# Banks of PSUM in tiles 1 to 14 of a gated-linear-attention kernel: three in turn for the projections and two for the heads' output, in place of four and one

## The chip, the cores and the metric

The kernel runs on all 8 cores of one Trainium2 chip, each with its own sequence of the batch and without any exchange between them. The metric is the device time in microseconds (us) of the slowest core. Below, PE is TensorE, DVE is VectorE, ACT is ScalarE, POOL is GpSimd and SP is the queue of SyncE.

## What is computed

Each core takes one sequence x of 4096 tokens by 1024 features through one layer, cut here to what matters:

```python
q = heads(x @ Wq) * dk**-0.5; k = heads(x @ Wk); v = heads(x @ Wv)   # 4 heads, dk 256, dv 512
gk = heads(log_sigmoid(x @ gk_w1 @ gk_w2 + gk_b2) / 16)
S  = S * exp(gk_t) + k_t (outer) v_t;   o_t = q_t @ S                # scan over tokens
o  = o * rsqrt(mean(o*o) + eps) * g_norm_w * silu(x @ Wg)            # per head
x  = layernorm(x + o @ Wo)
xr, xk = mixes of x_t and x_(t-1)
x  = layernorm(x + sigmoid(xr @ Wr.T) * (relu(xk @ Wk.T)**2 @ Wv.T))
```

The change lies in the first half: projections, scan and gate.

## The kernel before

The 4096 tokens are 16 tiles of 256; a tile is two chunks (c = 0, 1) of 128 tokens, and with four heads (h = 0 to 3) it has eight slots n = 0 to 7. Tile 0 has a schedule of its own, tiles 1 to 14 share one loop, and tile 15 (LAST) is mixed with the first output product. Then a second phase, with other uses of the banks, does the output product and the feed-forward part of all tiles.

In slot n of tile i, the PE executes in this order, which is written out by hand:

- two projection units of the NEXT tile: `v_unit` in slots 0 to 3 (line 513, 8 matmuls of 512 columns), `k_unit` in slots 4 and 5 and `q_unit` in slots 6 and 7 (line 533, 16 matmuls of 256 columns). Between the two, in slots 0 and 4, come the `scores` of the chunk (line 555). In slot 0 two `gate_product`s (line 503, two short matmuls each) stand before the first unit and two before the second;
- `scan_out` (lines 567 and 573, three matmuls), which makes one head's output o;
- `scan_state` (line 587, two matmuls), in banks 6 and 7;
- `g_unit` (line 513 with WG), the output gate's projection for the next slot's head. In slot 7 it is that of the next tile's first head.

Each result occupies one of PSUM's eight banks until its reader is done. Projections and gate products take banks from a ring `P`: a unit takes the bank that is next in turn, and the PE waits until the reader of that bank's former content has signalled. Heads' outputs take theirs from a ring `O`. `Ring.take` returns the bank and the event that frees it:

```python
    def take(self, freed_by):
        n = self.k % len(self.banks)
        before, self.freed[n] = self.freed[n], freed_by
        self.k += 1
        return self.banks[n], before
```

Bank 4 (`SC`) holds scores, bank 5 (`OB`) heads' output.

The readers: ACT reads gate products (`u_part`, line 838, Exp), v units (`v_out`, line 866, a cast), g units (`silu`, line 873) and squares each head's output (`square_o`, line 883). DVE reads k units (line 1082), q units (line 1095), and in `gate` (line 1146) each head's output, whose bank is free after that. ACT works in program order, too: in slot 0 the four `u_part`s come around the first `v_out`, then `square_o`, then `ln_part`; in slot 3 the five activations of `exps` (lines 851, 853, 857) stand between `square_o` and the `silu` of the g unit of chunk 1's first head. The functions Exp/Ln and Silu need different tables, so a table load precedes each change between them.

At the end of tile 0 the ring P has three banks (0, 1, 2) and O has two (5 and 3). In the kernel before, they are then made into four and one.

Of the kernel before, what the change touches and what calls it, by code (L numbers as in the profile page):

```python
# [89 lines left out]
def build(tb_, known):  # L90
# [25 lines left out]
    with ExitStack() as ES:  # L116
# [84 lines left out]
        SC, OB, DB = 4, 5, (6, 7)  # L201
# [12 lines left out]
        def slots(i):  # L214

            if i == 0:
                return [(0, 0), (0, 1), (1, 0), (0, 2), (1, 1), (0, 3), (1, 2), (1, 3)]
            return [(c, h) for c in range(2) for h in range(4)]
# [254 lines left out]
        def _(t):  # L473
            P = Ring([0, 1, 2, 3])
            O = Ring([OB])
# [31 lines left out]
            def token_unit(kind, i, c, g, W, freed):  # L507
                b, before = P.take((freed, i, c, g))
                place[kind, i, c, g] = b
                if before:  # L510
                    t.wait_ge(*at(*before))
                for k in range(8):
                    mm = t.matmul(bank(b), XB[i % 3][:, k * 256 + c * 128:k * 256 + c * 128 + 128],  # L513
                                  W[:, g * 4096 + k * 512:g * 4096 + (k + 1) * 512], start=(k == 0), stop=(k == 7))
                return mm
# [4 lines left out]
            def g_unit(i, c, h):  # L520
                if i == 0 and c == 0:
                    t.wait_ge(*at("wg%d" % h, 0))
                token_unit("g", i, c, h, WG, "ag").then_inc(*did("pg", i, c, h))

            def feature_unit(kind, i, p, W, freed):
                b, before = P.take((freed, i, p))
                place[kind, i, p] = b
                if before:
                    t.wait_ge(*at(*before))
                for e in range(2):  # L530
                    m = 2 * p + e
                    for k in range(8):
                        mm = t.matmul(bank(b, e * 256, e * 256 + 256), W[:, m * 1024 + k * 128:m * 1024 + (k + 1) * 128],  # L533
                                      XB[i % 3][:, k * 256:(k + 1) * 256], start=(k == 0), stop=(k == 7))
                return mm
# [69 lines left out]
            for n in range(4):  # L605
                b, before = P.take(("av", n // 2, n % 2, 0))
                place["v", n // 2, n % 2, 0] = b
                banks.append(b)
            for tile in range(2):
                for kp in range(4):  # L610
# [4 lines left out]
                    for c in range(2):  # L615
                        n = 2 * tile + c
# [54 lines left out]

            b3 = P.freed[P.banks.index(3)]
            P2, O2 = Ring([0, 1, 2]), Ring([OB, 3])
            P2.freed = [P.freed[0], P.freed[1], P.freed[2]]
            O2.freed = [None, b3]
            P, O = P2, O2
# [8 lines left out]
            for n, (c, h) in enumerate(slots(0)):  # L685
                scan_out(0, c, h)
                scan_state(0, c, h)
                for unit in woven.get(n, []):
# [5 lines left out]
                        z_product(2)  # L694
                    else:
                        g_unit(1, 0, 0)
            keep = P.freed + [O.freed[1]]
            order = [P.banks[(P.k + n) % 3] for n in range(3)] + [3]
            P = Ring(order)
            P.freed = [keep[b] for b in order]  # L700
            O, last_o = Ring([OB]), O.freed[0]
            O.freed = [last_o]

            for i in range(1, NT - 1):
                nxt = i + 1
                for n, (c, h) in enumerate(slots(i)):
                    if n == 0:
                        for p in range(2):
                            b, before = P.take(("au", nxt, p))
# [9 lines left out]
                    if n == 0:  # L719
                        for p in range(2, 4):  # L720
                            b, before = P.take(("au", nxt, p))
# [13 lines left out]
                    else:  # L735
                        g_unit(nxt, 0, 0)

            freed = dict(zip(P.banks, P.freed))
            P = Ring([0, 1])
            P.freed = [freed[0], freed[1]]  # L740
            place["w", 0, 0], place["w", 0, 1] = 2, DB[0]
            for n, (c, h) in enumerate(slots(LAST)):
                if n < 2:
# [286 lines left out]
        def _(v):  # L1030
# [57 lines left out]
            def q_out(i, p):  # L1088
                _, Fb = decays(i)
                v.wait_ge(*at("pq", i, p))  # L1090
                if p == 0:
                    v.wait_ge(*at("aem", i, 1))
                    if i >= 2:
                        v.wait_ge(*at("po", i - 2, 1, 3))
                v.tensor_tensor(
                    QF[i % 2][:, :].rearrange("p (c m t) -> p m c t", c=2, m=8)[:, 2 * p:2 * p + 2, :, :],
                    split(place.get(("q", i, p), 0)),
                    Fb[:, p * 512:(p + 1) * 512].rearrange("p (m c t) -> p m c t", m=2, c=2),
                    ALU.mult).then_inc(*did("vq", i, p))
# [292 lines left out]
```

## Time and profile before

| | |
|---|---|
| median of 3 runs | 1440.0 us (1439.02 to 1440.31) |
| the profiled execution | 1440.9 us |
| its span on the slowest core (core 6) | 1439.0 us |
| spans of the eight cores | 1434.8 to 1439.0 us |
| busy on that core | PE 1401.1 us, DVE 873.5, ACT 618.0, POOL 234.5 |
| mean granted TensorE clock | 0.995 to 0.997 of full speed |

The span runs from the first to the last instruction of a core; the program's time has 1.9 us more around it. Busy time is the sum of what an engine executes. A matmul of 512 columns is shown with 379 ns, though in a dense sequence the next begins 216 ns after it, so the start times in the timeline tell more than the PE's busy share.

### The profile page before, as it was taken

The page shows a single profiled execution, that of the slowest core. Times are in us where ns is not written, and L with a number is a line of the kernel's source. Part 1 is how long each engine was busy: PE and PEld are TensorE (multiplying, and loading weights), DVE is VectorE, ACT ScalarE, POOL GpSimd, SP SyncE. Part 2 cuts the span into 40 slices and gives each one's busy share as a digit, 9 for nine tenths or more (in the row PEclk, how much of TensorE's full clock was granted, in tenths as well). Part 3 has the DMA queues.
Part 4 walks back from the last instruction along what each step waited for, and adds up shares of the span by engine and source line. Part 5 has one row for each costly group of instructions (what it writes and reads, how often), then busy time and mean ns, then how long its engine had stood idle before and what let it go on. Part 6 is the DMA issues. An engine that isn't in the chain of part 4 may idle for free.

```text
span 1439.0 us, 25786 instructions; the slowest of 8 cores (1434.8 to 1439.0 us)
## 1 busy us (share of the span) xinstructions
PE 1401.1 (97%) x8320; PEld 789.3 (55%) x8320; DVE 873.5 (61%) x1432; ACT 618.0 (43%) x978; POOL 234.5 (16%) x649
## 2 busy tenths in 40 slices
PE   5999999999999999999999999999999999999996
PEld 2655565565565565566556554555555555555553
DVE  2476676667666666667667674655555555565554
ACT  2536446455455554554644623333333333333332
POOL 2011111111111111111111112222222122222211
PEclk9999999999999999999999999999999999999998
DMA  9972133234134134144112198254555445444411
GB/s 148 172 125 45 45 67 69 43 67 74 37 67 82 30 67 81 31 67 82 38 31 52 47 240 250 64 116 121 101 129 115 110 106 106 105 103 103 103 45 59
DMA packets 157831, 127.39 MB, mean 89 GB/s; under 512 B 135235, under 2 KB 135491, under 8 KB 154374
## 3 DMA queue, kind: packets, MB, share of 16 engines
q1 hardware_dynamic: 151798, 94.16, 27.4%
q0 software_dynamic: 5904, 31.59, 13.9%
q8 instruction: 71, 1.16, 0.3%
q14 instruction: 58, 0.48, 0.1%
HBM read 90.73 MB, written 44.04 MB: 94 GB/s over the span
## 4 chain that ended last, share of the span: by engine, by line
PE 95%; DMA 2%; issue 1%; DVE 1%; ACT 1%; POOL 0%; DVEq 0%; ACTq 0%; POOLq 0%
PE PS L513 30%; PE PS L533 16%; PE PS L597 15%; PE PS L787 8%; PE PS L800 8%; PE PS L813 7%; PE PS L573 4%; PE PS L587 4%; PE PS L567 2%; DMA WV<-wv 2%; PE PS L503 1%; PE PS L555 1%; PE PS L489 0%; DVE U L1129 0%; ACT F L853 0%
## 5 line engine op out<-in xcount | busy, mean ns | idle before, releaser
L1129 DVE SCALAR_TENSOR_TENSOR U<-U,EAC,PS 128x512 f32<-128x512 f32 x240 | 168.6, 744 | 127.1 <-PE PS L587 127.1
L513 PE MATMUL PS<-WG,XB 128*128 128x512 bf16 x1024 | 241.7, 379 | 0.0
L513 PE MATMUL PS<-WV,XB 128*128 128x512 bf16 x992 | 227.9, 381 | 3.2 <-DMA WV<-wv 1.3
L597 PE MATMUL PS<-WO,OT 128*128 128x512 bf16 x1024 | 225.7, 380 | 2.4 <-DVE WO L1154 2.4
L597 PEld LDWEIGHTS PS<-WO,OT 128*128 128x128 bf16 x1024 | 100.2, 98 | 123.7 <-issue 3.9
L513 PEld LDWEIGHTS PS<-WG,XB 128*128 128x128 bf16 x1024 | 99.1, 98 | 119.8 <-issue 3.0
L513 PEld LDWEIGHTS PS<-WV,XB 128*128 128x128 bf16 x992 | 96.3, 98 | 117.4 <-issue 8.6
L883 ACT ACTIVATE OG<-PS 128x512 bf16<-128x512 f32 x128 | 76.3, 596 | 169.4 <-PE PS L573 162.4
L403 POOL TENSOR_SCALAR MSQ<-SSQ 128x1 f32<-128x1 f32 x128 | 24.4, 190 | 745.5 <-ACT OG L883 745.4
L873 ACT ACTIVATE GR<-PS 128x512 bf16<-128x512 f32 x128 | 76.3, 597 | 138.0 <-PE PS L513 135.5
L1146 DVE SCALAR_TENSOR_TENSOR OG<-PS,RSD,GR 128x512 bf16<-128x512 f32 x128 | 96.0, 750 | 59.3 <-POOL RSD L406 56.8
L533 PE MATMUL PS<-XB,WK 128*128 128x256 bf16 x1024 | 118.8, 273 | 0.7 <-ACT V L866 0.7
L533 PE MATMUL PS<-XB,WQ 128*128 128x256 bf16 x1024 | 117.2, 273 | 0.0
L787 PE MATMUL PS<-XK,WKK 128*128 128x256 bf16 x1024 | 114.4, 273 | 0.0
L866 ACT CAST V<-PS 128x512 bf16<-128x512 f32 x128 | 74.4, 586 | 91.3 <-PE PS L513 89.1
L800 PE MATMUL PS<-WR,XR 128*128 128x512 bf16 x512 | 113.1, 379 | 0.0
L813 PE MATMUL PS<-WF,HH 128*128 128x512 bf16 x512 | 113.1, 379 | 0.0
L533 PEld LDWEIGHTS PS<-XB,WQ 128*128 128x128 bf16 x1024 | 100.1, 98 | 17.7
L533 PEld LDWEIGHTS PS<-XB,WK 128*128 128x128 bf16 x1024 | 99.5, 98 | 18.4 <-issue 1.1
L787 PEld LDWEIGHTS PS<-XK,WKK 128*128 128x128 bf16 x1024 | 100.1, 98 | 15.1 <-issue 0.4
L1138 DVE TENSOR_SCALAR SB<-U,EAC 128x512 bf16<-128x512 f32 x248 | 107.7, 476 | 0.0
L998 ACT ACTIVATE RS<-XY 128x1024 f32<-128x1024 f32 x31 | 32.8, 1057 | 158.6 <-DVE XY L1262 139.1
(108 smaller groups left out, 1587.3 us busy)
## 6 DMA issues: line engine op xcount, KB each, us to landing
og<-OG SPq DMA_DIRECT2D x64, 256.0 KB, 2.8
XY<-x SPq DMA_DIRECT2D x16, 1024.0 KB, 6.2
out<-XY SPq DMA_DIRECT2D x31, 512.0 KB, 3.3
XB<-xt POOLq DMA_DIRECT2D x16, 512.0 KB, 5.9
WG<-wg POOLq DMA_DIRECT2D x4, 1024.0 KB, 71.8
wobf<-wo POOLq DMA_DIRECT2D x4, 1024.0 KB, 10.8
WO<-wobf SPq DMA_DIRECT2D x2, 2048.0 KB, 13.6
WV<-wv POOLq DMA_DIRECT2D x3, 1024.0 KB, 28.8
```

The source lines that it names most:

```text
L513: mm = t.matmul(bank(b), XB[i % 3][:, k * 256 + c * 128:k * 256 + c * 128 + 128], W[:, g * 4096 + k * 512:g * 4096 + (k + 1) * 512], start ...
L533: mm = t.matmul(bank(b, e * 256, e * 256 + 256), W[:, m * 1024 + k * 128:m * 1024 + (k + 1) * 128], XB[i % 3][:, k * 256:(k + 1) * 256], s ...
L597: mm = t.matmul(PS[:, b * 512 + n * 512:b * 512 + (n + 1) * 512], OT[j % 2][:, k * 256 + c * 128:k * 256 + c * 128 + 128], WO[:, n * 8192 ...
L787: mm = t.matmul(PS[:, b * 512 + e * 256:b * 512 + (e + 1) * 256], WKK[:, m * 1024 + k * 128:m * 1024 + (k + 1) * 128], XK[j % 2][:, k * 25 ...
L800: mm = t.matmul(PS[:, b * 512 + n * 512:b * 512 + (n + 1) * 512], XR[j % 2][:, k * 256 + c * 128:k * 256 + c * 128 + 128], WR[:, n * 4096 ...
L813: mm = t.matmul(PS[:, b * 512 + n * 512:b * 512 + (n + 1) * 512], HH[j % 2][:, k * 256 + c * 128:k * 256 + c * 128 + 128], WF[:, n * 4096 ...
L866: a.copy(V[i % 2][:, c * 2048 + g * 512:c * 2048 + (g + 1) * 512], bank(place.get(("v", i, c, g), 0))).then_inc(*did("av", i, c, g))
L873: a.activation(gr(i, c, h), bank(place.get(("g", i, c, h), 0)), AF.Silu).then_inc(*did("ag", i, c, h))
L883: a.activation(og(i, c, h), bank(place.get(("o", i, c, h), 0)), AF.Square, accum_out=SSQ[:, k:k + 1]).then_inc(*did("asq", i, c, h))
L1129: v.scalar_tensor_tensor(us, us, EAC[pi % 3][:, m * 2 + pc:m * 2 + pc + 1], bank(DB[e]), ALU.mult, ALU.add).then_inc(*did("vst", i, c, h, e))
L1138: v.tensor_scalar(SB[:, m * 512:(m + 1) * 512], U[:, m * 512:(m + 1) * 512], EAC[i % 3][:, m * 2 + c:m * 2 + c + 1], None, ALU.mult).then_ ...
L1146: v.scalar_tensor_tensor(og(i, c, h), bank(place.get(("o", i, c, h), 0)), RSD[:, k:k + 1], gr(i, c, h), ALU.mult, ALU.mult).then_inc(*did( ...
```

## The change

The six statements that turn the rings of tile 0 (P: banks 0, 1, 2; O: banks 5, 3) into four and one (P: four banks, beginning with the one next in turn, then bank 3; O: bank 5) are left out. The rings of tile 0 are simply used on through tiles 1 to 14. Before tile 15, whose rings are P: 0 and 1, O: 5 in either kernel, the events that free the banks are collected from both rings. No instruction of any engine is added, removed or moved; which bank a matmul writes and a reader reads changes, and which event the PE waits for before it.

```diff
@@ -694,12 +694,6 @@
                         z_product(2)
                     else:
                         g_unit(1, 0, 0)
-            keep = P.freed + [O.freed[1]]
-            order = [P.banks[(P.k + n) % 3] for n in range(3)] + [3]
-            P = Ring(order)
-            P.freed = [keep[b] for b in order]
-            O, last_o = Ring([OB]), O.freed[0]
-            O.freed = [last_o]
 
             for i in range(1, NT - 1):
                 nxt = i + 1
@@ -735,9 +729,11 @@
-            freed = dict(zip(P.banks, P.freed))
+            freed = dict(zip(P.banks + O.banks, P.freed + O.freed))
             P = Ring([0, 1])
             P.freed = [freed[0], freed[1]]
+            O = Ring([OB])
+            O.freed = [freed[OB]]
```

## Rows read from the trace of the kernel before

**Rows 1.** The page, part 4: the chain that ended last, by engine

```profile
PE 95%; DMA 2%; issue 1%; DVE 1%; ACT 1%; POOL 0%; DVEq 0%; ACTq 0%; POOLq 0%
```

**Rows 2.** What TensorE waited for: total us, times, longest us

```profile
PE PS L597 <- DVE WO L1154: 2.4, 1, 2.4
...
PE PS L567 <- DVE OG L1146: 0.6, 1, 0.6
```

**Rows 3.** Timeline of TensorE, slots 0 and 1 of tile 5: start, duration, work

```profile
318.55 1.89 PE L513 MATMUL PS<-WV,XB 128*128 128x512 bf16 x8
320.28 0.61 PE L555 MATMUL PS<-QF,KF 128*128 128x128 bf16 x8
320.72 0.73 PE L503 MATMUL PS<-ZB,GW 128*128 128x256 bf16 x4
321.57 1.89 PE L513 MATMUL PS<-WV,XB 128*128 128x512 bf16 x8
...
330.63 1.89 PE L513 MATMUL PS<-WG,XB 128*128 128x512 bf16 x8
```

**Rows 4.** Timeline of ScalarE in the same slots

```profile
318.43 0.60 ACT L873 ACTIVATE GR<-PS 128x512 bf16<-128x512 f32 x1 [1.53 <-PE PS L513]
...
320.34 1.09 ACT L838 ACTIVATE F<-PS 128x512 f32<-128x512 f32 x2
321.31 0.59 ACT L866 CAST V<-PS 128x512 bf16<-128x512 f32 x1
...
323.55 0.58 ACT L866 CAST V<-PS 128x512 bf16<-128x512 f32 x1 [0.65 <-PE PS L513]
...
328.09 0.60 ACT L873 ACTIVATE GR<-PS 128x512 bf16<-128x512 f32 x1
```

**Rows 5.** Timeline of TensorE, slot 0 of tile 1

```profile
107.23 1.89 PE L513 MATMUL PS<-WV,XB 128*128 128x512 bf16 x8 [0.46 <-ACT GR L873]
...
109.84 1.89 PE L513 MATMUL PS<-WV,XB 128*128 128x512 bf16 x8
```

**Rows 6.** Timeline of ScalarE, slot 0 of tile 1

```profile
106.49 0.60 ACT L873 ACTIVATE GR<-PS 128x512 bf16<-128x512 f32 x1 [2.58 <-PE PS L513]
...
109.37 0.59 ACT L866 CAST V<-PS 128x512 bf16<-128x512 f32 x1
```

**Rows 7.** Timeline of ScalarE, slot 4 of tile 5

```profile
350.50 0.60 ACT L873 ACTIVATE GR<-PS 128x512 bf16<-128x512 f32 x1
```

**Rows 8.** Timeline of TensorE, slots 4 and 5 of tile 5

```profile
349.92 1.89 PE L513 MATMUL PS<-WG,XB 128*128 128x512 bf16 x8
...
355.14 0.38 PE L567 MATMUL PS<-V,PM 128*128 128x512 bf16 x1
```

**Rows 9.** Timeline, slot 4 of tile 14: TensorE

```profile
825.72 1.89 PE L513 MATMUL PS<-WG,XB 128*128 128x512 bf16 x8
```

**Rows 10.** Timeline, slot 4 of tile 14: ScalarE

```profile
826.30 0.60 ACT L873 ACTIVATE GR<-PS 128x512 bf16<-128x512 f32 x1
```

**Rows 11.** Timeline of VectorE, slot 4 of tile 5

```profile
352.97 0.75 DVE L1146 SCALAR_TENSOR_TENSOR OG<-PS,RSD,GR 128x512 bf16<-128x512 f32 x1 [1.53 <-POOL RSD L406]
```

**Rows 12.** Core 7: timeline of TensorE, and a stretch (PEclk is the third number from the end)

```profile
20.86 3.61 PE L618 MATMUL PS<-WV,XB 128*128 128x512 bf16 x16 [1.52 <-DMA XB<-xt]
16.00:22.00 6.00, 4.01 (x17) 1.36 (x16) 4.59 (x6) 2.36 (x3) 0.00 (x0) 1.00 1.05 167
```

**Rows 13.** Core 6: timeline of TensorE, and a stretch in tile 15

```profile
27.92 3.38 PE L513 MATMUL PS<-WV,XB 128*128 128x512 bf16 x8 [1.30 <-DMA WV<-wv]
859.00:866.00 7.00, 6.41 (x22) 2.61 (x23) 2.00 (x4) 0.69 (x2) 0.74 (x2) 0.76 1.05 281
```

**Rows 14.** The switch to tile 15: timeline of VectorE, then of TensorE

```profile
846.41 0.75 DVE L1146 SCALAR_TENSOR_TENSOR OG<-PS,RSD,GR 128x512 bf16<-128x512 f32 x1 [0.27 <-POOL RSD L406]
848.51 1.89 PE L597 MATMUL PS<-WO,OT 128*128 128x512 bf16 x8
```

**Rows 15.** Timeline of VectorE, slot 0 of tile 15

```profile
851.51 1.40 DVE L1129 SCALAR_TENSOR_TENSOR U<-U,EAC,PS 128x512 f32<-128x512 f32 x2 [2.30 <-PE PS L587]
```

## The prediction

> **What bounds the kernel now.** I read first the chain that ended last: the PE's own work makes 95% of it [rows 1]. So a wait that is put in front of a matmul lengthens the span one for one, and a faster DVE or ACT gives nothing, unless the PE waits for it. Second, the list of what the PE waited for. A wait for the bank of a head's output stands there as a wait of line 567 for the gate on DVE (line 1146): it occurs once, with 0.6 us [rows 2], and the timeline has that one in tile 15, where the O ring has one bank in both kernels. In tiles 1 to 14 the second head bank therefore has no wait to remove. Third, the timelines of PE and ACT, next to each other, for one whole tile. There a reader should do what the bank ring does: for each unit find the end of the reader that freed its bank, four units back now, three units back after the change, and compare it with the unit's start.
>
> **What the ring does in one tile.** A tile takes 28 banks from P: three a slot, and four more for the gate products of slot 0. In order: gate product, gate product, v, gate product, gate product, v', g, and then seven times two projection units and one g. With four banks a unit waits for the reader of the unit four places back, with three for that of three places back. The unit sizes are 1.73 us for most (318.55 to 320.28 [rows 3]), so three places back is usually some 4 us or more before. It is little in two kinds of place: around the short gate products, and where ACT's reader is late.
>
> **The price of a hand-over** stands in the trace. ACT's two reads of gate products end at 320.34 + 1.09 = 321.43 [rows 4], and the v' unit, whose bank the second of them frees, begins at 321.57 [rows 3]: 0.14 us. In tile 1 the ring of before begins with the bank used longest ago and puts bank 3 last, so that its third unit, v, gets the bank of the g unit three places back, which is just the case of the changed kernel: silu ends at 106.49 + 0.60 = 107.09 [rows 6] and v begins at 107.23, with an idle time shown [rows 5]: again 0.14 us. I take 0.14.
>
> **Slot 4: the g unit behind the exponentials.** The g unit of slot 4, of head 1 of chunk 1, is three places behind that of head 0 of chunk 1, made in slot 3. Its silu is the late one: on ACT there stand before it a table load, the five activations of `exps`, and another table load, end to end; it runs from 350.50 to 351.10 [rows 7]. The PE now begins the g unit of slot 4 at 349.92 [rows 8], since its bank, that of the unit four places back, is long free. With three banks it begins at 351.10 + 0.14 = 351.24, so it is 1.32 us late. ACT's chain to that silu has its start in the v units and heads of slot 3 and hangs on nothing that the delayed g unit makes, so the delay doesn't grow. Tile 14 says the same: silu ends at 826.90 [rows 10], the g unit starts at 825.72 [rows 9], 827.04 - 825.72 = 1.32. The first and last looked at being equal, and all 14 tiles having this sequence, I take 14 x 1.32 = 18.5 us.
>
> **Slot 0: the v units around the gate products.** The first v takes the bank of the g unit just before the gate products. Its silu ends at 318.43 + 0.60 = 319.03 [rows 4], so v may start at 319.17 instead of 318.55 [rows 3]: 0.62 us late. Part is given back, as v' already waits for ACT now. After the change: v starts at 319.17, and the scores 1.73 later, at 320.90; the third gate product follows after 0.44 (320.28 to 320.72 [rows 3]) at 321.34, the fourth 0.22 later at 321.56 (the second read, at 321.43, plus 0.14 gives 321.57), and v' could start at 321.79. But v' now needs the bank of v, so the cast must be done: 321.31 + 0.59 = 321.90, plus 0.14 = 322.04 [rows 4]. Against 321.57 that is 0.47. The cast itself isn't later: v's last matmul ends at 319.17 + 1.89 = 321.06, and a cast begins 0.09 after its unit's end (321.57 + 1.89 = 323.46, cast at 323.55 [rows 3, 4]), that is at 321.15, while ACT is busy with the gate products until 321.31 anyway. This cover is only 0.16 us. What exceeds it would delay v' one for one. So 0.47 in the 13 tiles 2 to 14, 6.1 us. In tile 1 v waits already; there only v' is moved, from 109.84 [rows 5] to 109.37 + 0.59 + 0.14 = 110.10 [rows 6], 0.26.
>
> **The other places** have room. The tightest: the g unit of slot 1 at 330.63 [rows 3] needs the bank of the silu that ends at 328.69 [rows 4], 1.94 before it. K and q units are three places from their kind, a whole slot. For the heads, the tightest is slot 5: the gate of slot 4 ends at 353.72 [rows 11] and the next head begins at 355.14 [rows 8], 1.42 later; with two banks this room grows by a slot, which is worth nothing. At the switch to tile 15 the PE waits for bank 3 explicitly, before the first output product; that is the gate of tile 14's last head, which ends at 846.41 + 0.75 = 847.16, while the product begins at 848.51 [rows 14]: 1.35 to spare. DMA and POOL queues carry the same instructions; nothing is moved past them, and a later PE only gives transfers more time.
>
> **The sum**: 14 x 1.32 + 13 x 0.47 + 0.26 = 18.48 + 6.11 + 0.26 = 24.85 us. Against the profiled execution, 1439.0 of span and 1440.9 in all, this is 1463.8 and 1465.8. The median of the runs is 0.9 below the profiled one, so I say 1464.9.
>
> **Bounds.** From below: if all of slot 0 were absorbed, 18.5 stays, 1458.5. The single wait of 2.4 us for the scaled WO [rows 2] could take up delay only if its chain didn't begin at the PE; but DVE begins that chain's last part at 851.51 after idling 2.30 us for the PE [rows 15]. From above: if in slot 0 the 0.62 were paid in full, 13 x 0.15 = 2.0 more, 1466.9.
>
> **Rivals.**
> *The clock falls at the new waits.* The PE idles 14 times for 1.32 us more. On core 6 the clock fell to 1.2 GHz near 28 us, after two waits close together; the 8 matmuls there took 3.38 us, against 1.89 [rows 13, 3], and that row had 1.30 of idle before it. In tile 15, after the 2.4 us wait, the stretch 859 to 866 had 0.76 of the clock, so 7.0 x 0.24 = 1.7 us was lost [rows 13]. Against it: core 7 had 1.52 us of idle in one piece, with the clock at 1.00 around it [rows 12], and the wait here is shorter, alone, and in dense work. If it fell every time: 14 x 1.7 = 23.8 more, 1488.7. The Trainium skill, page "TensorE: Matmul & The Clock Gate", section "A second HAM failure mode: psum-queue depth-cycling", has this mechanism: a matmul kernel that cycles its PSUM queue idles so often between groups that its clock goes back and forth between the two levels. By that rule the sum is 48.6 instead of 24.85; the row of core 7 speaks against it here. 7 in 100.
>
> *The head's bank was the real limit.* If PE now lost time on the single bank OB, two would win it back: 24.85 / 112 heads = 0.22 us a head would do for no change, 1440.0. The gate's release would have to be over 1.42 + 0.22 us later than [rows 11] shows, so I see nothing for it. 2 in 100; with it goes, at 1 in 100, that the ring's takes don't fall as counted and readers are in time, again 1440.
>
> *Delay is taken up at the switch to tile 15.* With WO's transfer and its scaling ahead of a later PE, the 2.4 us wait and the 1.7 us of clock behind it [rows 2, 13] vanish: 1464.9 - 4.1 = 1460.8. For it: WO is loaded after a v unit that is before the last slot-4 wait. Against it: DVE idles for the PE inside that very chain [rows 15], and its earlier work, too, follows the PE's units. 6 in 100.
>
> **How the numbers follow.** The forecast has the remaining 84 in 100, with its own range 1462 to 1467.5. The range to hold 8 in 10 takes in the switch's 1460.8 and two falls of the clock (3.4) above 1466.9: 1460 to 1471. A measurement of this kernel tells about 0.2%, 2.9 us, from no change; every case but the second rival's 3 in 100 is slower than that. Slower 0.97; of the 3, I give same 0.02, and faster 0.01 for a second head bank that brings more than the waits cost.
>
> **What the changed profile would show.** Line 513 waits for ACT line 873 in the list of the PE's waits: 14 times 1.16 and 14 times 0.46, for 1.32 and 0.62 by start times (a row counts idle from the modelled end of a matmul, 1.89 - 1.73 = 0.16 late [rows 3]). In the timeline, the g unit of slot 4 begins 0.14 us after the silu of the g unit before it, in each of 14 tiles; v' begins 0.14 after v's cast. The distance from tile start to tile start goes from 52.8 us (107.23 to 318.55 is four tiles [rows 5, 3]) to 54.6. Line 567 has its one wait of 0.6 as before. PEclk stays at 1.00 in 106 to 860 us; a lower value there speaks for the first rival. Wrong I'd be if ACT's order under the later PE made the silu later still, or if the delayed g unit pushed DVE's gates into the next head.

## The result: 1.7% slower, by two waits a tile

| | before | changed |
|---|---|---|
| median | 1439.5 us (1439.0 to 1440.3, 4 runs) | 1464.65 us (1463.8 to 1465.3, 4 runs) |
| ratio, 95% interval | | 1.0173 (1.0159 to 1.0186) |
| span of the profiled execution, slowest core | 1439.0 us | 1463.1 us (core 5) |
| granted TensorE clock, mean | 0.995 to 0.997 | 0.994 to 0.997 |

In some executions the cores of one die run at a lower clock and the time is 4 to 10% longer (among those below one each of 1567, 1560, 1585 and 1494 us, and one of 1509 us of the kernel before); the medians and ratios here are those of the others.

The forecast was 1464.9 us. Of the changed kernel, the chain that ended last (the page, part 4) has this, where the PE had 95% before [rows 1]:

```profile
PE 87%; ACT 6%; issue 3%; DMA 2%; DVE 1%; POOL 0%; ACTq 0%; DVEq 0%; POOLq 0%
```

ScalarE has come onto the path, though it executes just what it did (978 instructions in both kernels, 618 us of busy time). What the PE waited for (line, releaser: total us, times, longest us; lines up to 694 are those of before, the later ones are smaller by 4):

```profile
PE PS L513 <- ACT GR L869: 23.0, 28, 1.2
...
PE PS L597 <- DVE WO L1150: 2.4, 1, 2.4
...
PE PS L567 <- DVE OG L1142: 0.6, 1, 0.6
```

There is one new line of any size, 28 waits for a silu, two in each of 14 tiles. Before, there was one such wait, in tile 1 [rows 5]. The heads' one wait, of 0.6 us in tile 15, is as it was [rows 2].

Slot 0 of tile 5, timeline of TensorE and then of ScalarE (start, duration, work):

```profile
324.29 0.60 PE L503 MATMUL PS<-ZB,GW 128*128 128x256 bf16 x4
325.35 1.89 PE L513 MATMUL PS<-WV,XB 128*128 128x512 bf16 x8 [0.46 <-ACT GR L869]
327.07 0.61 PE L555 MATMUL PS<-QF,KF 128*128 128x128 bf16 x8
327.52 0.61 PE L503 MATMUL PS<-ZB,GW 128*128 128x256 bf16 x4
328.22 1.89 PE L513 MATMUL PS<-WV,XB 128*128 128x512 bf16 x8
329.95 0.38 PE L567 MATMUL PS<-V,PM 128*128 128x512 bf16 x1
```

```profile
324.61 0.60 ACT L869 ACTIVATE GR<-PS 128x512 bf16<-128x512 f32 x1 [1.53 <-PE PS L513]
325.22 1.28 ACT L834 ACT_TABLE_LOAD   x1
326.51 1.08 ACT L834 ACTIVATE F<-PS 128x512 f32<-128x512 f32 x2
327.49 0.59 ACT L862 CAST V<-PS 128x512 bf16<-128x512 f32 x1
```

The kernel before has its first gate product and its first head here, and in slot 4 its state matmuls:

```profile
318.11 0.60 PE L503 MATMUL PS<-ZB,GW 128*128 128x256 bf16 x4
...
323.29 0.38 PE L567 MATMUL PS<-V,PM 128*128 128x512 bf16 x1
...
349.49 0.59 PE L587 MATMUL PS<-V,KT 128*128 128x512 bf16 x2
```

The silu ends at 325.21 and the first v starts at 325.35. The cast ends at 328.08 and v' starts at 328.22. Both hand-overs take 0.14 us. Take the first gate product as the tile's start. In the changed kernel v comes 1.06 us after it and v' 2.87 behind v, at 3.93; before, v came at 0.44 and v' 3.02 behind it, at 3.46. The first head begins 5.66 us after the tile's start (329.95 - 324.29), where it was 5.18 before (323.29 - 318.11), so the tile loses 0.48 here. v itself is 0.62 late; the list shows 0.46 of that, as it counts idle time only from the modelled end of the matmul ahead, and 0.14 is given back at v'.

Slot 4 of the same tile, ScalarE and then TensorE:

```profile
355.87 1.28 ACT L869 ACT_TABLE_LOAD   x1
357.16 0.60 ACT L869 ACTIVATE GR<-PS 128x512 bf16<-128x512 f32 x1
```

```profile
356.14 0.59 PE L587 MATMUL PS<-V,KT 128*128 128x512 bf16 x2
357.90 1.89 PE L513 MATMUL PS<-WG,XB 128*128 128x512 bf16 x8 [1.17 <-ACT GR L869]
```

The silu ends at 357.76 and the g unit starts at 357.90, 0.14 later. From the state matmuls to the g unit it is 1.76 us now; before, it was 0.43 (349.49 to 349.92), so 1.33 is lost. [Rows 7, 8] are the same places before: silu's end at 351.10, g already at 349.92. After it nothing else is late: the k unit follows at 359.63, as soon as the g unit is through.

The clock stays up through all 28 waits (stretch from the first of these tiles to the last, PEclk is the third number from the end):

```profile
106.00:860.00 754.00, 729.64 (x4509) 418.10 (x4510) 485.70 (x760) 387.96 (x653) 94.10 (x243) 1.00 0.30 58
```

Over a tile: 0.48 + 1.33 = 1.81, times 14 is 25.3, less 0.2 in tile 1, where v waited before too; 25.1 us were measured. The distance from one tile's start to the next says the same, apart from tiles 1 and 4: 52.87 us in the kernel before, 54.67 in the changed one.

### The profile page after: what moved, and what is told of

It is laid out like the page before. It is cut to its first block, busy times and chain, and to the rows that moved or that the text cites. A ratio compares the mean times of both kernels' runs of the same rounds, so it can differ in the third digit from the quotient of the medians.

```text
span 1463.1 us, 25786 instructions; the slowest of 8 cores (1459.4 to 1463.1 us)
## 1 busy us (share of the span) xinstructions
PE 1403.6 (96%) x8320; PEld 787.2 (54%) x8320; DVE 874.8 (60%) x1432; ACT 618.4 (42%) x978; POOL 234.5 (16%) x649
## 4 chain that ended last, share of the span: by engine, by line
PE 87%; ACT 6%; issue 3%; DMA 2%; DVE 1%; POOL 0%; ACTq 0%; DVEq 0%; POOLq 0%
PE PS L513 28%; PE PS L597 15%; PE PS L533 12%; PE PS L783 8%; PE PS L796 8%; PE PS L809 7%; PE PS L573 3%; PE PS L587 3%; ACT F L849 2%; PE PS L567 2%; DMA WV<-wv 2%; ACT L847 1%; ACT GR L869 1%; ACT F L853 1%; PE PS L555 1%
```

## The experiments

Each is one small edit. The kernel before ran beside them, with 1439.5 us in the first four and, on another chip, 1440.8 in the last three; where the chip differs, compare the ratios. The diffs show the lines that matter; `...` stands for what is left out.

**The second head bank alone.** Three banks for P, and the O ring back at one; bank 3 idles.

```diff
+            O, b3_freed = Ring([OB]), O.freed[1]
+            O.freed = [("vgt", 0, 1, 2)]
...
             for i in range(1, NT - 1):
```

> The changed kernel with the second head bank taken away again: three banks for projections, one for heads, bank 3 idle. My theory: no head waits for its bank in tiles 1 to 14 with one bank either (1.42 us to spare at the tightest), so the time is that of the changed kernel, 1464.7 us, within 1. Rival, the second head bank gives something that covers part of the cost: slower than 1464.7, by 0.22 us a head (25 us) if it were the head's bank that decides.

Measured: 1464.4 us, ratio 1.0171 (1.0157 to 1.0185). The waits are the same two in each tile, and no wait for a gate has appeared in tiles 1 to 14:

```profile
PE PS L513 <- ACT GR L872: 23.0, 28, 1.2
```

So the heads' second bank gives and costs nothing that can be measured, and the 25 us are the price of taking the fourth bank from the projections, with units and banks in this order.

**The slot-4 hand-over with four banks.** A method exchanges the next two entries of a ring, and is called before the g unit of slot 4:

```diff
+    def swap(self):
+        a, b = self.k % len(self.banks), (self.k + 1) % len(self.banks)
+        self.banks[a], self.banks[b] = self.banks[b], self.banks[a]
+        self.freed[a], self.freed[b] = self.freed[b], self.freed[a]
...
+                    if n == 4:
+                        P.swap()
                     if n < 7:
                         g_unit(i, *slots(i)[n + 1])
```

In the kernel before, this gives the g unit the bank of the g unit ahead of it.

> The kernel before, four and one banks, with one exchange in the ring in slot 4 of each tile: the g unit there takes the bank of slot 3's g unit, and the next k unit the bank that was due. My theory: the place of the hand-over costs, not the number of banks, so 14 x 1.33 = 18.6 us come back with four banks: 1439.5 + 18.6 = 1458.1. Rival, the number of banks (or what the heads do in bank 3) makes the cost: 1439.5.

Measured: 1458.1 us, ratio 1.0125 (1.0110 to 1.0141), 18.5 us above the kernel before. Tile 5 again, ScalarE and TensorE:

```profile
355.83 0.60 ACT L880 ACTIVATE GR<-PS 128x512 bf16<-128x512 f32 x1
```

```profile
356.57 1.67 PE L518 MATMUL PS<-WG,XB 128*128 128x512 bf16 x7 [1.16 <-ACT GR L880]
```

Silu's end at 356.43, the g unit at 356.57. The list of waits has 15 of them for a silu, one a tile and the one in tile 1 that was there before:

```profile
PE PS L518 <- ACT GR L880: 16.8, 15, 1.2
```

With all four banks in use, a single pairing of unit and bank costs three quarters of what the change cost. In slot 4 the cause is which bank the g unit gets, not the number of banks.

**The same exchange with three banks.** In the changed kernel it gives the g unit the bank of the slot's first k unit, and the next k unit the bank that silu frees.

> The changed kernel, three and two banks, with one exchange in the ring in slot 4: the g unit there takes the bank of the first k unit of that slot, which DVE has read some 1.7 us before, and the next k unit takes the bank of slot 3's g unit, 0.4 us after its silu. My theory: slot 4's wait goes, 14 x 1.33 = 18.6 us; slot 0's stays (13 x 0.48 + 0.26 = 6.5); the exchange moves the first g unit of tile 15 to a bank that is read 0.6 us too late, once: 1464.65 - 18.6 + 0.6 = 1446.6. Rival, that three banks are too few and the wait moves to the k unit or another: 1455 to 1465.

Measured: 1446.5 us, ratio 1.0048 (1.0033 to 1.0064). TensorE in tile 5:

```profile
319.25 1.89 PE L518 MATMUL PS<-WV,XB 128*128 128x512 bf16 x8 [0.46 <-ACT GR L876]
...
350.05 0.59 PE L592 MATMUL PS<-V,KT 128*128 128x512 bf16 x2
350.49 1.89 PE L518 MATMUL PS<-WG,XB 128*128 128x512 bf16 x8
352.21 3.66 PE L538 MATMUL PS<-XB,WK 128*128 128x256 bf16 x32
```

Slot 0 waits as before the exchange. In slot 4 the g unit comes 0.44 after the state matmuls and the k units follow at once. The waits for a silu are 15, slot 0's in the 14 tiles and one at the switch to tile 15, where the g unit starts 1.06 us after the scores instead of 0.44:

```profile
PE PS L518 <- ACT GR L876: 7.1, 15, 0.7
```

The 18.1 us between this kernel and the changed one are slot 4's 18.6 less that 0.6 (18.0 expected), and the 7.0 left above the kernel before are slot 0's 6.5 and the same 0.6.

**Slot 0 in another order, with four banks.** The third and fourth gate product go behind v' on the PE; in ScalarE's program their two reads (`u_part`) go behind the second `v_out` in the same way, which the diff doesn't show:

```diff
-                    if n == 0:
-                        for p in range(2, 4):
-                            b, before = P.take(("au", nxt, p))
-                            gate_product(nxt, p, b, before)
                     if n < 4:
                         v_unit(nxt, n // 2, 2 * (n % 2) + 1)
...
+                    if n == 0:
+                        for p in range(2, 4):
+                            b, before = P.take(("au", nxt, p))
+                            gate_product(nxt, p, b, before)
```

> The kernel before, with the third and fourth gate product of slot 0 put behind the second v unit, on the PE and in ScalarE's order. In the kernel before, the fourth gate product waits 0.14 us and the second v unit 0.27 us for ScalarE's reads of the first two, in each of 14 tiles. My theory: with 2.17 us of scores and v unit in their place the reads are done, 14 x 0.41 = 5.7 us go: 1433.8, and no other wait appears, the later square and ln having over 1 us to spare. Rival, ScalarE's longer queue in slot 0 makes the gate or the silu late and the gain is taken back: 1439 or more.

Measured: 1434.4 us, ratio 0.9965 (0.9952 to 0.9977), 5.1 us under the kernel before. TensorE on core 2, slot 0 of tile 5:

```profile
313.32 0.60 PE L503 MATMUL PS<-ZB,GW 128*128 128x256 bf16 x4
313.76 1.89 PE L513 MATMUL PS<-WV,XB 128*128 128x512 bf16 x8
315.48 0.61 PE L555 MATMUL PS<-QF,KF 128*128 128x128 bf16 x8
315.93 1.89 PE L513 MATMUL PS<-WV,XB 128*128 128x512 bf16 x8
317.66 0.60 PE L503 MATMUL PS<-ZB,GW 128*128 128x256 bf16 x4
318.09 0.38 PE L567 MATMUL PS<-V,PM 128*128 128x512 bf16 x1
```

No gap is left; the first head comes 4.77 us after the tile's start instead of 5.18. So it is in tiles 2 to 14. Tile 1 gains nothing: its v waits 0.62 for the silu in both kernels, which leaves ScalarE time for the reads, and its first head comes 5.39 us after the start in both. The 14 x 0.41 = 5.7 of the expectation is therefore one tile too many; 13 x 0.41 is 5.3. Tile 4, whose waits were 0.28 longer in the kernel before, loses those too, which makes 5.6, with 5.1 measured.

The list of waits of the kernel before has 0.2 us of all this, once, in tile 4 (line 503 for line 838). The other waits, 0.14 and 0.27 us in a tile, are in no list, because each is shorter than or close to the modelled tail of the matmul ahead. Only the starts show them: in [rows 3], four gate matmuls of 0.11 us each take from 320.72 to 321.57.

**Both, with three banks.** The changed kernel with the exchange of slot 4 and this order of slot 0.

> The changed kernel, three and two banks, with the exchange of slot 4 and with the third and fourth gate product behind the second v unit. My theory: slot 4's wait is gone as before, and of slot 0's loss of 0.48 against the kernel before only 0.22 a tile stay (the first v waits 0.62, the later reads cover the rest, 5.40 against 5.18 us from the tile's start to its first head): 1439.5 + 13 x 0.22 + 0.6 = 1443.0, so three banks cost 3.5 us where 25 were paid. Rival: with only three banks the moved gate products run into the reads and the order gives nothing, 1447.

Measured: 1443.7 us against 1440.8 of the kernel before on that chip, ratio 1.0020 (1.0010 to 1.0029): 2.8 us, with 3.5 expected. The first head comes 5.39 us after the tile's start, 0.21 later than in the kernel before, as expected. Three banks can do nearly what four did in the kernel before, if the slow reads are kept away from the next takes. They don't do what four can: the four-bank kernel with the same order of slot 0 has 0.9965, so between the best found with three and with four banks there are still 0.55%, some 8 us.

**The switch to tile 15.** The four-bank kernel with the later gate products, and on VectorE the last two scalings of WO put into its idle time:

```diff
+                if n == 0:
+                    scale_wo(1, 1)
+                    scale_wo(1, 2)
                 state(LAST, c, h)
...
-                if n < 2:
-                    scale_wo(1, 1 + n)
```

> Four and one banks with the gate products later, and at the switch to tile 15 the last two scalings of WO on VectorE (0.7 us each) put before the first state update, where VectorE idles 2.3 us for the PE. My theory: the PE's wait of 2.4 us (2.56 by start times) for WO goes and the clock does not fall behind it, another 1.7 us: 1434.4 - 4.2 = 1430.2. Rival, that another release comes last there (ScalarE's scaled part of WO, or the gate): some 1433 to 1434.

Measured: 1434.0 us against 1440.8, ratio 0.9950 (0.9936 to 0.9964). The interval overlaps that of the run without this edit, 0.9965, so as a whole it is inconclusive. The mechanism did come: the 2.4 us wait is gone, and from the g unit ahead of it to the next g unit it is 4.53 us (core 0) where the run without the edit has 8.78 (its core 6), the 4.2 expected. The stretch around it, which ran at 0.76 in the kernel before [rows 13], has the full clock (core 0):

```profile
843.00:857.00 14.00, 13.37 (x68) 6.24 (x68) 9.86 (x18) 5.15 (x9) 2.23 (x6) 1.00 0.93 193
```

In the profiled executions the median span of a die's cores is 1430 us without this edit and 1428 with it, but the slowest core has 1431.3 after 1431.5. That slowest core, core 0, has new waits in place of the one, the largest for VectorE's XK and for a transfer into OT:

```profile
PE PS L787 <- DVE XK L1241: 1.5, 1, 1.5
...
PE PS L597 <- DMA OT<-og: 0.8, 1, 0.8
```

The other cores don't have these two, and what keeps them from the full 4.2 us stays open. The time is the rival's, 1433 to 1434, but the release that the rival named is not seen: at the place itself the g unit and the product behind it take 3.46 us to the next head, as they do without a wait.

**One more step: two banks and three.**

```diff
+            P_, O_ = P, O
+            P = Ring([1, 0])
+            P.freed = [P_.freed[1], P_.freed[0]]
+            O = Ring([OB, 3, 2])
+            O.freed = [O_.freed[0], O_.freed[1], P_.freed[2]]
```

> A further step in the direction of the change: two banks in turn for projections and three for heads. Worked out by the same walk along the ring, per tile, against the kernel before: 2.78 us in slot 0, 1.23 in slot 1 (the silu behind ln and a table load), 4.17 in slot 4 (the second k unit must wait for the silu behind the exponentials): 8.2, so 1439.5 + 14 x 8.2 = 1554 us with the clock at full speed. Whether the clock falls behind a wait of 4.2 us is open: if it does in each of the 14 tiles, at 1.7 us each as at the switch to tile 15, 1578. Rival, that a shorter ring costs in proportion to the one bank already taken: 1465 to 1500.

Measured: 1598.1 us, ratio 1.1089 (1.1072 to 1.1106). TensorE on core 2 in tile 5:

```profile
362.22 0.38 PE L503 MATMUL PS<-ZB,GW 128*128 128x256 bf16 x2
...
365.19 1.89 PE L513 MATMUL PS<-WV,XB 128*128 128x512 bf16 x8 [1.53 <-ACT F L840]
366.91 0.61 PE L555 MATMUL PS<-QF,KF 128*128 128x128 bf16 x8
...
368.58 1.89 PE L513 MATMUL PS<-WV,XB 128*128 128x512 bf16 x8 [0.25 <-ACT F L840]
...
373.11 1.89 PE L513 MATMUL PS<-WV,XB 128*128 128x512 bf16 x8
375.84 1.89 PE L513 MATMUL PS<-WV,XB 128*128 128x512 bf16 x8 [0.84 <-ACT GR L875]
...
394.63 0.61 PE L555 MATMUL PS<-QF,KF 128*128 128x128 bf16 x8
399.26 3.57 PE L533 MATMUL PS<-XB,WK 128*128 128x256 bf16 x16 [4.02 <-ACT GR L875]
```

The walk along the ring holds where the clock is full: v' is 6.36 after the tile's start instead of 3.46, 2.90 late (2.78 expected); the second v of slot 1 adds 1.00 (1.23 expected), since it starts 2.73 after the one before it instead of 1.73; the second k unit starts 4.63 after the scores' start instead of 0.44, 4.19 late (4.17 expected). Together this is 8.1 us a tile, or 113 us in 14 tiles. But 157 us were lost against this chip's 1440.8. The rest, 44 us or 3.1 a tile, is the clock. Core 6, slot 4 of tile 3:

```profile
274.78 3.57 PE L533 MATMUL PS<-XB,WK 128*128 128x256 bf16 x16 [4.01 <-ACT GR L875]
...
280.07 1.89 PE L513 MATMUL PS<-WG,XB 128*128 128x512 bf16 x8
```

The 16 matmuls behind the wait take 3.57 us instead of 1.91, and from this k unit to the g unit it is 5.29 us instead of 2.85 (347.07 to 349.92 in the kernel before). So the fall costs 2.4 us here. By the same two starts on core 2 it costs 2.4 to 2.7 in eleven of the 14 tiles and 1.3 to 1.5 in the other three, 32 us in all. A second fall comes in slot 0 of eight tiles, behind two waits close together, of 0.7 and 1.5 us, and costs 1.5 to 1.6 each, 12 us in all; the other six tiles have the same two waits without a fall, as tile 5 above (v at 365.19 and the scores 1.72 behind it). 32 + 12 is the missing 44. Stretches of core 6 around two of the slot-4 waits and around one slot 0, and one over twelve tiles, read:

```profile
273.00:280.00 7.00, 5.00 (x20) 3.11 (x22) 0.69 (x1) 1.90 (x3) 0.00 (x0) 0.51 0.88 140
399.00:406.00 7.00, 5.03 (x20) 3.08 (x22) 0.69 (x1) 1.90 (x3) 0.00 (x0) 0.52 0.89 145
238.00:245.00 7.00, 4.97 (x24) 2.33 (x26) 0.69 (x1) 3.29 (x6) 0.00 (x0) 0.76 0.09 35
106.00:900.00 794.00, 689.96 (x3966) 388.05 (x4039) 434.76 (x679) 353.28 (x587) 86.03 (x221) 0.94 0.26 47
```

A stretch's clock times its length overstates the loss where the PE idles in it, as it does for about 2 of the 7 us in the first two; the start times don't. Both numbers put down beforehand, 1554 without a fall and 1578 with one of 1.7 us a tile, were too low: the fall behind this wait mostly costs more, and the one in slot 0 was not foreseen. The rival's 1465 to 1500 is far off.

## Why the prediction was right

The time, 1464.65 for 1464.9 (25.1 us more than the kernel before, for 24.85), and its steps:

- **Wait on the path.** The PE's chain was the bound, so each wait should lengthen the span in full. 25.1 us of time came with 1.81 us a tile. Right.
- **The hand-over price, 0.14 us.** It is 0.14 in both places of the changed kernel. Right.
- **Slot 4, 14 x 1.32.** 1.33 in the trace; the exchange put into the four-bank kernel adds 18.5 us, and taken out of the three-bank one it returns 18.1 with a known 0.6 against it. Right, from both sides.
- **Slot 0, 13 x 0.47 + 0.26.** 0.48 in the trace. With the slot-4 wait exchanged away the rest is 7.0 us, 0.6 of it from the exchange: 6.4, as forecast. Right within what the runs can tell. The cover of 0.16 us for the cast held: it begins right behind ScalarE's reads, not behind v.
- **Two heads' banks are worth nothing.** 1464.4 with one bank, 1464.65 with two. Right.
- **The clock stays.** 1.00 in 106 to 860 us, behind 14 waits of 1.33 and 14 of 0.62. The rival had 7 in 100. Its price of 1.7 us a fall was read from one stretch; the falls at two banks, behind a longer wait, cost 1.3 to 2.7.
- **Delay taken up at the switch.** The 2.4 us wait stands there unchanged, since its chain begins behind the PE; it took nothing up.
- **Missed: the distance from tile to tile.** The text gave 54.6 us, from 52.8. Between the same two v units it is now 325.35 less 106.38 (TensorE, below) over four tiles, 54.7. The basis was off, since the v of tile 1 already waited 0.62 in the kernel before, and one tile of the stretch is 0.28 us longer in both kernels: the silu ahead of tile 4 begins that much later behind its g unit, for a reason that these runs leave open. From tile start to tile start it is 52.87 and 54.67 in all the other tiles from tile 2 on, so the added 1.8 was right. The sum didn't use the distance.

```profile
106.38 1.89 PE L513 MATMUL PS<-WV,XB 128*128 128x512 bf16 x8 [0.46 <-ACT GR L869]
```

The order of slot 0 was not in the prediction at all. It had read the 0.41 us of waits there as something the new wait would overlap with, which it did, and a change that removes them is 5.1 us faster than the kernel before.

## What to carry to other kernels

With a ring of banks, what counts is the pair: for each unit, the end of the reader of the unit n places back against the unit's start. Walk the ring once through the period with the timelines of both engines; where a short unit stands between, or the reader sits behind a table load or a long run of other work, the distance in units says little. Before giving up a bank or asking for one more, try which unit takes which bank and the order of the short units: here, with three banks, the pairing gave back 18 of 25 us and the order 4 more, and with four banks the order alone gained 5.

Waits of the PE shorter than the modelled tail of the matmul ahead (0.16 us for 512 columns) are in no list of waits. Compare start-to-start times with those of the same unit elsewhere.

## What the runs showed of the hardware

The waits here are as the list counts them. The PE's clock didn't react to waits of 1.17 us (1.33 by start times) in dense work, 14 in a span on each core. It fell after the one wait of 2.4 us in tile 15 (0.76 over the 7 us from 859) and after waits of 4.0 us in all 14 tiles of the two-bank kernel, where it went down to the lower of its two levels and back: 0.51 over 273 to 280 us, 1.00 over 262 to 270. Two shorter waits close together, 0.7 and 1.5 us, took it down in eight of those tiles and not in the other six. The fourth bank was worth 25 us and the third 132: the longer waits account for most of the jump, 113 of 157 us against the kernel before, and the clock for the other 44. The section of the Trainium skill that the first rival drew on ("TensorE: Matmul & The Clock Gate", "A second HAM failure mode: psum-queue depth-cycling") tells of a matmul kernel that cycles its PSUM queue and idles so often between groups that the clock goes back and forth. The two-bank kernel behaves so, with PEclk at 0.94 over 106 to 900 us; the three-bank kernel, with 1.00, doesn't.
